# Splitting transfers, moving the value weights' low halves, and swapping halves ahead of the cosine product in a two-layer transformer

**Profile.** How to read it: one execution, slowest core, us unless ns; L and a number is a source line. 1 busy time by engine, 2 the same in 40 slices (tenths; PEclk the granted TensorE clock), 3 DMA queues, 4 the chain that set the end, 5 groups by cost and what they waited for, 6 DMA issues and landing times. The chain is left out here.

```text
span 1645.1 us, 25544 instructions
## 1 busy us (share of the span) xinstructions
PE 1457.6 (89%) x8482; PEld 963.9 (59%) x8482; DVE 1019.9 (62%) x2904; ACT 725.1 (44%) x1300; POOL 961.7 (58%) x1460
## 2 busy tenths in 40 slices
PE   6679998998887799999999999868999899888686
PEld 4335555555553578788888888733455455454265
DVE  6777677677667478521321423478777768767447
ACT  4367656656655534221121212135664654663410
POOL 5346547547553768786384483344875865864543
PEclk9799999999998999999999999979999999999798
DMA  6555665655786372230230240355345346457432
GB/s 197 152 140 151 162 148 165 180 163 164 217 246 192 106 249 90 92 114 7 78 96 7 96 154 7 105 149 170 114 103 130 113 123 155 124 165 217 121 128 77
DMA packets 165059, 220.58 MB, mean 134 GB/s; under 512 B 16832, under 2 KB 126912, under 8 KB 161856
## 3 DMA queue, kind: packets, MB, share of 16 engines
q1 hardware_dynamic: 154624, 188.27, 39.7%
q0 software_dynamic: 5984, 29.36, 5.7%
q10 hardware_dynamic: 4320, 1.31, 0.3%
HBM read 152.04 MB, written 66.06 MB: 133 GB/s over the span
## 5 line engine op out<-in xcount | busy, mean ns | idle before, releaser
L988 DVE CUSTOM_DVE_ANT_0 banks<-banks,m_a_later 128x512 f32<-128x512 f32 (+3 forms) x1024 | 478.2, 515 | 180.3 <-PE banks L1258 178.4
L1258 PE MATMUL banks<-m_a_ks,m_a_qs 96*128 96x512 bf16 (+3 forms) x1024 | 230.9, 311 | 44.5 <-DVE m_a_fm L988 34.4
L1296 PE MATMUL banks<-m_a_qs,m_a_ks 99*128 99x512 bf16 (+3 forms) x1024 | 215.2, 309 | 22.9 <-DMA m_a_qs<-m_a_mneg 15.5
L830 ACT ACTIVATE m_a_pt<-banks 128x512 f32<-128x512 f32 x256 | 152.5, 596 | 178.8 <-PE banks L1296 97.0
L832 ACT ACTIVATE m_a_pt<-banks 128x768 f32<-128x768 f32 x256 | 207.3, 810 | 3.9 <-PE banks L1302 2.8
L1296 PEld LDWEIGHTS banks<-m_a_qs,m_a_ks 99*128 99x128 bf16 x1024 | 82.4, 99 | 187.3 <-issue 97.5
L1336 PE MATMUL banks<-m_a_pt,m_a_vaug 128*17 128x512 f32 (+3 forms) x2048 | 181.6, 450 | 4.6 <-ACT m_a_vaug L811 2.3
L124 PE MATMUL banks<-m_x_hi,m_part 128*128 128x512 f32 x448 | 176.5, 394 | 6.9 <-DVE m_pl L1746 4.1
L1258 PEld LDWEIGHTS banks<-m_a_ks,m_a_qs 96*128 96x128 bf16 x1024 | 94.9, 100 | 138.1 <-DVE m_a_fm L988 75.7
L126 PE MATMUL banks<-m_x_hi,m_part 128*128 128x512 f32 x448 | 175.1, 391 | 0.0
L125 PE MATMUL banks<-m_x_lo,m_part 128*128 128x512 f32 x448 | 174.9, 390 | 0.0
(11 more groups left out here) (245 smaller groups left out, 3185.8 us busy)
## 6 DMA issues: line engine op xcount, KB each, us to landing
m_a_qs<-q_planes SPq DMA_DIRECT2D x64, 192.0 KB
m_a_ks<-k_planes SPq DMA_DIRECT2D x64, 192.0 KB
x<-m_y SPq DMA_DIRECT2D x44, 256.0 KB, 2.8
m_a_wpiece<-in_w SPq DMA_DIRECT2D x84, 128.0 KB, 6.0
m_a_meanpiece<-in_mean_w SPq DMA_DIRECT2D x84, 128.0 KB, 5.8
m_raw<-in_w SPq DMA_DIRECT2D x21, 512.0 KB, 6.8
m_raw<-in_mean_w SPq DMA_DIRECT2D x21, 512.0 KB, 8.0
q_planes<-m_pl SPq DMA_DIRECT2D x24, 384.0 KB, 2.6
```

What stands on the lines that cost most here:

```text
L830: act.activation(pt[:, G % PTR, 0:T], ps[1][:, 0:T], ACT.Exp, scale=float(D) ** -0.5).then_inc(exp_done, 1)
L988: ins = dve.tensor_tensor_reduce(region, region, later[:, T - c:T], 1.0, LOWEST, ALU.add, ALU.max, fm[:, G // QUAD % 2, G % QUAD, i:i + 1])
L1258: return pe.matmul(ps[0][:, S_AT[i]:S_AT[i] + P * (i + 1)], qs[0:ROWS, q % RING, c0 + i * P:c0 + (i + 1) * P], ks[0:ROWS, q % RING, c0:c0 ...
L1296: return pe.matmul(ps[1][:, ST_AT[j]:ST_AT[j] + T - P * j], ks[0:rows, q % RING, c0 + j * P:c0 + (j + 1) * P], qs[0:rows, q % RING, c0 + P ...
```

**Starting point.**

| What | Value |
|---|---|
| time, median of 3 runs | 1647.15 us (1646.77 to 1649.12) |
| the profiled execution's own time | 1646.87 us |
| its span in the profile | 1645.1 us |
| TensorE matmuls busy | 1457.6 us (89%) |
| VectorE busy | 1019.9 us (62%) |
| GpSimd busy | 961.7 us (58%) |
| ScalarE busy | 725.1 us (44%) |
| queue of software DMA (issued by GpSimd) | 29.36 MB, 5.7% of 16 engines |

**Computes.**

```python
B, T, C, n_head = 4, 512, 512, 32          # h = C // n_head = 16
def attention(x, wq, wk, wv, wo, sin, cos):
    q, k, v = (proj(x, w) for w in (wq, wk, wv))
    # second layer; the first pairs neighbouring channels instead of halves,
    # and the kernel reorders its channels so that both work on halves
    rot = lambda a: concatenate([-a[..., h // 2:], a[..., :h // 2]], -1)
    q = q * cos + rot(q) * sin
    k = k * cos + rot(k) * sin
    scores = where(causal, einsum('bnth,bnsh->bnts', q, k) / sqrt(h), -inf)
    out = einsum('bnts,bnsh->bnth', softmax(scores), v).reshape(B, T, C)
    return einsum('btc,dc->btd', out, wo)
x = layernorm(x + attention(x, ...))       # layer 0
x = layernorm(x + ffn(x))                  # binary-difference weights
x = layernorm(x + attention(x, ...))       # layer 1
x = layernorm(x + quantised_ffn(x))
```

**Patch.** The loads of 1 MB that GpSimd issues near the end of the attention phases become loads of 512 KB, in pairs of row blocks, and are spread over other steps. The low halves of the first layer's value weights are made on GpSimd ahead of step 0 instead of on VectorE in steps 0 and 1; ScalarE makes the high halves two groups earlier. For the groups made in the steps, ScalarE's swap now waits only for the group and not for the product with the cosine; VectorE's product reads the swapped copy, half by half, instead of PSUM, behind the first row maximum of its step, and GpSimd's product with the sine, which overwrites that copy, waits for it. The last subtraction of two sequences moves from GpSimd to the end of VectorE's list.

```diff
+END_W_AT = (104, 106, 107, 108)
+END_X_AT = ((110, 111, 114, 115), (122, 123, 126, 127), (132, 133, 135, 136))
...
@@ GpSimd
+            def value_low(k):
+                pool.wait_ge(w_hi_done[2], k + 1)
+                pool.tensor_tensor(w_lo[2][:, k, :], wraw[2][:, k, :], w_hi[2][:, k, :].bitcast(F32),
+                                   ALU.subtract).then_inc(w_done[2], 1)
...
+                if split_x and 3 <= n < 6:
+                    value_low(n - 3)
+                if split_x and n == 5:
+                    value_low(3)
...
-                if j is not None:
+                if j is not None and j < NQUADS // 2 - 1:
                     split_at(j)
                 n = qk_at(s - 2)
                 if n is not None:
-                    pool.wait_ge(swapped, 2 * (n - GROUPS_QK) + 2)
-                    pool.tensor_tensor(rope_b(n), rope_b(n), sinr[:, :], ALU.mult).then_inc(rope_c, 1)
                     if select and 0 <= s - LAG < NH:
                         keep_first(s - LAG)
+                    pool.wait_ge(rope_mul, 2 * (n - GROUPS_QK) + 2)
+                    pool.tensor_tensor(rope_b(n), rope_b(n), sinr[:, :], ALU.mult).then_inc(rope_c, 1)
                     pool.wait_ge(rope_c, n - GROUPS_QK + 1)
-                    pool.wait_ge(rope_mul, n - GROUPS_QK + 1)
                     pool.tensor_tensor(rope_a(n), rope_a(n), rope_b(n), ALU.add).then_inc(rope_sum, 1)
...
-                if pairs and s == 116:
-                    for t in range(TT):
-                        pool.wait_ge(hi_stored[t], 16)
-                    pool.wait_ge(v_done, TT * B)
-                    pool.dma_start(x_hi[:, :, :], xt_out[0][0]).then_inc(next_x_in, 16)
-                if pairs and s == 119:
-                    for i in range(2):
-                        pool.wait_ge(lo_stored[i], 32)
-                    pool.dma_start(x_lo[:, :, :], xt_out[1][0]).then_inc(next_x_in, 16)
+                if pairs and s in (118, 119, 122, 123):
+                    half, pair = (118, 119, 122, 123).index(s) // 2, s % 2
+                    ks_ = slice(2 * pair, 2 * pair + 2)
...
+                    pool.dma_start((x_hi, x_lo)[half][:, ks_, :], xt_out[half][0][:, ks_, :]).then_inc(next_x_in, 16)
...
-                if p is not None:
+                if p is not None and p < len(EARLY) - 1:
                     i = EARLY[p]
                     pool.wait_ge(hi_made, p + 1)
                     pool.tensor_tensor(split(i, 1), ...).then_inc(lo_made, 1)
...
-                    if s in (104, 105):
-                        half = s - 104
+                    if s in END_W_AT:
+                        half, pair = divmod(END_W_AT.index(s), 2)
+                        ks_ = slice(2 * pair, 2 * pair + 2)
                         pool.wait_ge(qk_done, GROUPS_QK * B)
-                        pool.dma_start((m.end_w_hi, m.end_w_lo)[half][:, :, :], end[0][half]).then_inc(end_w_in, 16)
-                    for b, when in ((0, (112, 114)), (1, (117, 119)), (2, (134, 136))):
+                        pool.dma_start((m.end_w_hi, m.end_w_lo)[half][:, ks_, :], end[0][half][:, ks_, :]).then_inc(end_w_in, 16)
+                    for b, when in enumerate(END_X_AT):
...
@@ ScalarE
             def swap(n):
-                act.wait_ge(rope_mul, n - GROUPS_QK + 1)
-                if n >= GROUPS_QK + 2:
-                    act.wait_ge(rope_sum, n - 1)
+                act.wait_ge(qk_done, n + 1)
+                act.wait_ge(rope_sum, n - 1)
                 act.activation(rope_b(n)[0:64, :], pj[64:P, :], ACT.Copy).then_inc(swapped, 1)
                 act.activation(rope_b(n)[64:P, :], pj[0:64, :], ACT.Copy).then_inc(swapped, 1)
...
-                if split_x and 4 <= n < 4 + KT:
-                    weight_hi(2, n - 4)
+                if split_x and 2 <= n < 2 + KT:
+                    weight_hi(2, n - 2)
...
@@ VectorE
+            def by_cosine(n):
+                dve.wait_ge(swapped, 2 * (n - GROUPS_QK) + 2)
+                if n < GROUPS_QK + 2:
+                    dve.wait_ge(rope_sum, n - 3)
+                else:
+                    dve.wait_ge(plane_l, n - 1)
+                a, b = rope_a(n), rope_b(n)
+                dve.tensor_tensor(a[0:64, :], b[64:P, :], cosr[0:64, :], ALU.mult).then_inc(rope_mul, 1)
+                dve.tensor_tensor(a[64:P, :], b[0:64, :], cosr[64:P, :], ALU.mult).then_inc(rope_mul, 1)
...
             for s in range(S_END):
                 Q, h = s // 4, s % 4
-                n = qk_at(s - 2)
-                if n is not None:
-                    dve.wait_ge(qk_done, n + 1)
-                    if n < GROUPS_QK + 2:
-                        dve.wait_ge(rope_sum, n - 3)
-                    else:
-                        dve.wait_ge(plane_l, n - 1)
-                    dve.tensor_tensor(rope_a(n), pj[:, :], cosr[:, :], ALU.mult).then_inc(rope_mul, 1)
...
                     row_max(s, 0, 3)
+                n = qk_at(s - 2)
+                if n is not None:
+                    by_cosine(n)
...
-                if split_x and s < 2:
-                    weight_lo(2, 2 * s)
-                    weight_lo(2, 2 * s + 1)
...
+            if pairs:
+                p = len(EARLY) - 1
+                dve.wait_ge(hi_made, p + 1)
+                dve.tensor_tensor(split(EARLY[p], 1), ...).then_inc(lo_made, 1)
+            j = NQUADS // 2 - 1
+            dve.wait_ge(at_hi_done, j + 1)
+            dve.tensor_tensor(at_lo[:, j % 4, :], at[:, :], at_hi[:, j % 4, :].bitcast(F32),
+                              ALU.subtract).then_inc(at_lo_done, 1)
```

More of the change, by code:

```diff
@@ L570, in _ @@
             if pairs:
-                sp.wait_ge(next_x_in, 32)
+                sp.wait_ge(next_x_in, 64)
                 sp.wait_ge(part_in[7], 32)
@@ L574, in _ @@
                 for b in range(B - 1):
-                    sp.wait_ge(end_x_in[b], 32)
+                    sp.wait_ge(end_x_in[b], 64)
             for t in range(TT):
@@ L717, in _ @@
                     pool.memset(ones[:, :], 1.0).then_inc(ones_row, 1)
-                if pairs and s == 116:
-                    for t in range(TT):
-                        pool.wait_ge(hi_stored[t], 16)
-                    pool.wait_ge(v_done, TT * B)
-                    pool.dma_start(x_hi[:, :, :], xt_out[0][0]).then_inc(next_x_in, 16)
-                if pairs and s == 119:
-                    for i in range(2):
-                        pool.wait_ge(lo_stored[i], 32)
-                    pool.dma_start(x_lo[:, :, :], xt_out[1][0]).then_inc(next_x_in, 16)
+                if pairs and s in (118, 119, 122, 123):
+                    half, pair = (118, 119, 122, 123).index(s) // 2, s % 2
+                    ks_ = slice(2 * pair, 2 * pair + 2)
+                    if s == 118:
+                        for t in range(TT):
+                            pool.wait_ge(hi_stored[t], 16)
+                        pool.wait_ge(v_done, TT * B)
+                    if s == 122:
+                        for i in range(2):
+                            pool.wait_ge(lo_stored[i], 32)
+                    pool.dma_start((x_hi, x_lo)[half][:, ks_, :], xt_out[half][0][:, ks_, :]).then_inc(next_x_in, 16)
                 p = early(s, RAW_AT)
@@ L748, in _ @@
                 if following:
-                    if s in (104, 105):
-                        half = s - 104
+                    if s in END_W_AT:
+                        half, pair = divmod(END_W_AT.index(s), 2)
+                        ks_ = slice(2 * pair, 2 * pair + 2)
                         pool.wait_ge(qk_done, GROUPS_QK * B)
-                        pool.dma_start((m.end_w_hi, m.end_w_lo)[half][:, :, :], end[0][half]).then_inc(end_w_in, 16)
-                    for b, when in ((0, (112, 114)), (1, (117, 119)), (2, (134, 136))):
+                        pool.dma_start((m.end_w_hi, m.end_w_lo)[half][:, ks_, :], end[0][half][:, ks_, :]).then_inc(end_w_in, 16)
+                    for b, when in enumerate(END_X_AT):
                         if s in when:
-                            half = when.index(s)
+                            half, pair = divmod(when.index(s), 2)
+                            ks_ = slice(2 * pair, 2 * pair + 2)
                             if half == 0:
@@ L762, in _ @@
                                     pool.wait_ge(lo_stored[i], 32 * (b + 1))
-                            pool.dma_start((m.end_hi, m.end_lo)[half][b][:, :, :], xt_out[half][b]).then_inc(end_x_in[b], 16)
+                            pool.dma_start((m.end_hi, m.end_lo)[half][b][:, ks_, :],
+                                           xt_out[half][b][:, ks_, :]).then_inc(end_x_in[b], 16)
                     if 124 <= s < 124 + TT:
@@ L1143, in _ @@
                                              in1=raw(i, 1), op0=ALU.mult, op1=ALU.add).then_inc(w_made, 1)
+            if pairs:
+                p = len(EARLY) - 1
+                dve.wait_ge(hi_made, p + 1)
```

(11 more changed lines are left out.)

**Effect.** Slower: a run takes 4.0% more time than it did.

The change makes the kernel slower: 1714.38 us median of four runs (1708.79 to 1720.78) against 1648.13 us; the ratio is 1.0404, 95% interval 1.0371 to 1.0437. The profiled execution took 1720.78 us, its span is 1719.1 us.

The account below looks back on a forecast made before the run. It took TensorE to be held in the query and key groups until ScalarE empties the one projection bank; savings of 9 (groups) + 5 (value weights) + 1 (loads, subtractions) = 15 us gave 1632 us, range 1615 to 1650.

Parts of the forecast that it names:

- Up to 21 us of TensorE's wait for the swap can go: 48 later query and key groups: taking the cosine product out ahead of ScalarE's swap frees about 21 of TensorE's 29.5 us wait.
- They give back about half of the 21 us: Same groups: doubled product, GpSimd's chain begun behind it and later row maxima cost about half, leaving a net gain near 9 us.
- the sign of the sum: Whole kernel: the terms 9 + 5 + 1 make 15 us saved; chance of faster 0.76.
- The case named for the other side: Query and key steps, VectorE and GpSimd the limit: 48 groups lose 0.3 us each, 14 against 6 saved, 1655 us; slower 0.14.
- A half takes as long as the whole: VectorE's cosine product: each half takes 0.69 us like the whole tile, so 48 times 0.69, or 33 us, more work.
- 5 us of the value weights: Start of first layer: GpSimd takes over VectorE's splitting of the value weights earlier; 5 of 7.9 us counted as saved.
- 1 us for the smaller loads and the last subtractions: The smaller loads and the last subtractions moved to VectorE together count as 1 us saved.

**Why the prediction was wrong.**

The prediction said 1632 us, and 1714.38 us was measured.

**Main cause.** ScalarE's swap copies the two halves of a group of queries or keys, and the change put VectorE's product with the cosine behind it. There the product became a serial link from one group's swap to the next. ScalarE's list has the middle of a group's three bf16 planes ahead of the swap of the next group, so that swap can wait for the whole chain of the group before: swap, cosine product, sine product, sum, planes. Two cosine instructions of 0.69 us entered this chain, and the sine product behind them rose from 1.30 to 1.77 us. Followed back from each swap to the one before, the way runs over the cosine instructions in 39 of 42 pairs and over the sine product in 28; before the change it ran over TensorE's own work in 27 and over the sine product in 6. The distance from swap to swap grew from 7.81 to 9.59 us, and the steps in which queries and keys are made from 383.8 to 461.9 us, which is 78.1 us. With only the order of swap, cosine and sine product put back the kernel took 1639.59 us, so this part costs about 75 us.

**"Up to 21 us of TensorE's wait for the swap can go": this step failed.** It read ScalarE's 21.0 us of idle time before the swap as what holds the swap back. That was only the rest that remained, 0.4 us for each of 48 groups. The main part was in ScalarE's order, behind the middle plane, and in TensorE's own work, and the product with the cosine ran in their shadow. Taken out of that shadow and put behind the swap, it cost its full length. TensorE's wait for the swap rose from 29.5 to 37.9 us.

**"They give back about half of the 21 us": this step failed too, and with it the sign of the sum.** The prediction named the longer GpSimd chain, the doubled product and the delayed row maxima, and priced them as a share of the gain, without a reason for the share. They are links of a loop and add up in every group. On average the sine product starts 1.58 us behind the swap in place of 0.12, and takes 1.71 us in place of 1.32. Less the 0.4 us saved, this makes an estimate of 1.4 us a group. Measured were 1.78 us over all pairs, and 1.53 over those at the full granted clock. The case named for the other side had the longer chain right at 0.3 us a group, five times too small. Its reason, VectorE and GpSimd as the limit, was not: in the steps with groups GpSimd's busy share fell from 79% to 70% and VectorE's from 74% to 72%.

**Two loops, and not one.** In the 14 pairs of swaps whose way does not run over the sine product, it runs over the row maxima, which now stand behind the cosine product in VectorE's list, and over TensorE's transposed maxima. With the cosine product moved behind all row maxima, TensorE's wait for them fell from 44.6 to 11.7 us, and the kernel still took 1718.73 us in one run: the row maxima now lay on the way to the sine product. With the sine product in a buffer of its own in the second layer it took 1725.74 us, but there VectorE and GpSimd slowed each other. Neither run frees one loop and leaves the other as it was. With the middle plane placed behind the next swap, which opens the loop over the planes, the changed kernel took 1678.73 us. The kernel with the old order of the products took 1665.03 us with the same move: the distance between the two fell from about 75 us to 13.7. It was not tried to free the sine product and the row maxima together, and with the move TensorE waits 34.4 us for row maxima in the kernel with the old order, against 10.6 without it. This other limit may hide more of the added work. Apart from that, the same added work costs 75 us with one place of the middle plane and 13.7 us with the other, so most of its cost comes from where it stands.

**The clock.** The prediction did not mention it. The mean granted clock in the steps with groups was 0.99 before and 0.94 after, while TensorE's matmuls filled 91% and 80% of them. Pairs of groups at the full clock show 1.53 of the 1.78 us, so the lower clock goes with some 12 us of the loss by estimate. Which of the two follows from the other was not tried.

**"A half takes as long as the whole": right.** The halves took 0.683 and 0.690 us against 0.692 us for the whole. As one instruction, which leaves the halves swapped and so computes something else, the product gave back 39 us in one run. About half of the 75 us is thus the second instruction, with a sine product that was 0.3 us faster without it, and half is the place behind the swap.

**"5 us of the value weights": the mechanism was right, and the gain was lost.** TensorE's wait of 6.8 us for the value weights is gone, and the first eight steps became 6.4 us shorter (35.6 to 29.2 us), but the next eight 7.4 us longer. The first exponential hardly moved: it stands in ScalarE's list behind a weight piece of the FFN, for which GpSimd waits. GpSimd and ScalarE there, kernel before:

```profile
69.87 2.14 POOL L713 TENSOR_TENSOR m_a_wpiece<-m_a_wpiece,m_a_meanpiece 128x256 f32<-128x256 f32 x3 [6.73 <-DMA m_a_meanpiece<-in_mean_w]
...
70.62 0.42 ACT L913 ACTIVATE m_a_wpiece<-m_a_wpiece 128x256 f32<-128x256 f32 x1 [5.08 <-POOL m_a_wpiece L713]
...
71.57 0.60 ACT L830 ACTIVATE m_a_pt<-banks 128x512 f32<-128x512 f32 x1
```

And in the kernel after:

```profile
69.35 2.12 POOL L723 TENSOR_TENSOR m_a_wpiece<-m_a_wpiece,m_a_meanpiece 128x256 f32<-128x256 f32 x3 [14.17 <-DMA m_a_meanpiece<-in_mean_w]
...
70.11 0.42 ACT L927 ACTIVATE m_a_wpiece<-m_a_wpiece 128x256 f32<-128x256 f32 x1 [10.91 <-POOL m_a_wpiece L723]
...
71.00 0.59 ACT L844 ACTIVATE m_a_pt<-banks 128x512 f32<-128x512 f32 x1
```

GpSimd arrives earlier, waits 14.17 us in place of 6.73 for the same transfer, and the exponential starts 0.57 us sooner.

**"1 us for the smaller loads and the last subtractions": too small.** With only the order of swap, cosine and sine product put back the kernel is 10 us faster than before (ratio 0.9942, 0.9923 to 0.9961), and steps 104 to 127 of the two attention phases are 13.0 us shorter in its profile, 9.0 of them in the second layer. There ScalarE's wait for a store fell from 7.5 to 1.9 us and TensorE's for the small transfer of maxima from 4.0 to 1.0 us. In the first layer ScalarE's wait for such a store rose from 1.9 to 4.2 us, and the gain of 4.0 us is gone by the start of the second. How much of this is the split loads and how much the moved subtractions was not separated.

**What to carry to other kernels.**

Before an operation is moved behind another, follow one item of work around all engines until the same instruction of the next item: an in-order list can close a loop that no buffer shows, and an operation that ran in its shadow costs its full length, once per item, when it becomes a link. Idle time ahead of an instruction names only what released it last, and what that idle time can give back says nothing of what the new order costs, so look also for what stands in front of it in the same list. Where the busy shares fall while the time rises, look for such a loop and not for a full engine. Where a delay is removed at the start of a chain, look for the next fixed event, such as a transfer that lands at its own time, before counting it as a gain.

**What the runs showed of the hardware.**

The sine product on GpSimd took about 1.27 us in the six groups of the changed kernel in which only row maxima, which read one of their two inputs from PSUM, ran beside it. It took about 1.77 us in the other 42, in which VectorE's last plane, with two inputs in SBUF, ran beside it. With the cosine product behind all row maxima no plane ran beside it, and it took 1.26 to 1.29 us in all 48. In the other direction, with the sine product in a buffer of its own, VectorE's plane began 0.6 us after GpSimd's product and took about 1.65 us in place of 0.69, in 18 of 24 groups. The Trainium skill, page "SBUF — State Buffer", section "Who interferes with whom", says that a VectorE instruction with two SBUF inputs contends with a GpSimd instruction that reads SBUF, and that the one that comes second waits for the other; these traces agree in kind: the one that began second lost 0.5 us on GpSimd and 0.95 us on VectorE. The plane that began 0.05 us ahead of the sine product kept its 0.69 us.

The cosine product over 64 partitions took as long as over 128: medians of 0.683 and 0.690 us against 0.692 and 0.693 us for 512 columns. Splitting it by partitions doubled VectorE's time for it.
